# Twelve convolutions on eight 64x32 tiles, or six pairs of them on sixteen 32x32 tiles

**Trace summary.** One profiled execution on the slowest core, in us unless ns is written; L12 is line 12 of the kernel. 1 busy time (PEld: TensorE's weight loads), 2 busy tenths in 40 slices (PEclk: granted clock), 3 DMA queues, 4 the chain that ended last, 5 costly groups with the idle time before them and its releaser, 6 DMA issues.

```text
span 910.1 us, 27155 instructions; the slowest of 8 cores (899.6 to 910.1 us)
## 1 busy us (share of the span) xinstructions
PE 765.5 (84%) x11810; PEld 447.8 (49%) x11810; DVE 680.0 (75%) x1068; ACT 458.1 (50%) x714; POOL 317.6 (35%) x331
## 2 busy tenths in 40 slices
PE   0588694998998999898798979489999799989986
PEld 0256442464545646444465754246544464645444
DVE  4899668767777756699778984876767785678786
ACT  0687593635456443124568747454443644422562
POOL 0769967300144200014259705760013440001432
PEclk9999796999999999999899989799999999999999
DMA  8142440026642022784138100002555200266416
GB/s 253 53 129 49 99 146 0 7 70 147 147 115 61 1 47 66 204 229 124 36 107 244 46 2 0 1 1 68 121 138 147 71 1 2 68 142 160 113 37 183
DMA packets 58181, 82.72 MB, mean 91 GB/s; under 512 B 6864, under 2 KB 35280, under 8 KB 57040
## 3 DMA queue, kind: packets, MB, share of 16 engines
q1 hardware_dynamic: 58064, 80.99, 33.4%
HBM read 31.06 MB, written 13.11 MB: 49 GB/s over the span
## 4 chain that ended last, share of the span: by engine, by line
PE 58%; DVE 24%; issue 7%; ACT 4%; POOL 2%; DMA 2%; SPq 1%; DVEq 0%; POOLq 0%; ACTq 0%
PE PS L1643 15%; PE PS L1561 12%; DVE CT L1122 6%; PE PS L1670 4%; PE PS L1508 4%; PE PS L1741 3%; PE PS L1750 3%; PE PS L1585 2%; PE PS L1491 2%; PE PS L1475 2%; PE PS L1436 2%; DVE ST L1030 2%; PE PS L1628 2%; PE PS L1518 2%; DMA XN<-in_x 1%
## 5 line engine op out<-in xcount | busy, mean ns | idle before, releaser
L1643 PE MATMUL PS<-CT,CW 64*32 64x512 f16 x5760 | 181.3, 384 | 19.6 <-issue 10.9
L702 POOL TENSOR_TENSOR OQ<-OQ,DN 128x512 f32<-128x512 f32 x24 | 32.5, 1352 | 384.9 <-ACT DN L904 384.9
L1122 DVE COPY CT<-CT 32x2176 f16<-32x2176 f16 x192 | 152.2, 793 | 10.4 <-DMA CT<-QKV 4.4
L1643 PEld LDWEIGHTS PS<-CT,CW 64*32 64x32 f16 x5760 | 81.2, 93 | 91.5 <-issue 37.6
L1561 PE MATMUL PS<-XN,W 128*128 128x512 f16 x528 | 115.3, 379 | 4.5 <-DVE QKV L1132 3.5
L1132 DVE SCALAR_TENSOR_TENSOR QKV<-PS,QKV 128x512 f16<-128x512 f32 x96 | 65.3, 690 | 48.4 <-ACT QKV L871 48.4
L871 ACT ACTIVATE QKV<-PS 128x512 f16<-128x512 f32 x96 | 56.9, 597 | 72.1 <-PE PS L1561 67.6
L1561 PEld LDWEIGHTS PS<-XN,W 128*128 128x128 f16 x528 | 51.0, 98 | 68.4 <-DVE QKV L1132 5.1
L897 ACT ACTIVATE KTb<-PS 128x512 f32<-128x512 f32 x32 | 19.1, 595 | 90.8 <-PE PS L1585 90.8
L715 POOL TENSOR_TENSOR QAL_SPLIT<-QA,QAH_SPLIT 128x512 fp32r<-128x512 f32 x28 | 39.7, 1419 | 67.2 <-ACT QAH_SPLIT L932 67.2
L1491 PE MATMUL PS<-QS_SPLIT,PD 128*128 128x512 f32 x192 | 55.2, 427 | 7.1 <-ACT QS_SPLIT L801 4.2
(11 more groups left out here) (179 smaller groups left out, 1537.7 us busy)
## 6 DMA issues: line engine op xcount, KB each, us to landing
CT<-QKV SPq DMA_DIRECT2D x192, 144.5 KB, 2.8
X<-in_x SPq DMA_DIRECT2D x4, 2048.0 KB, 11.6
QA<-OQ SPq DMA_DIRECT2D x64, 128.0 KB, 3.1
out_y<-X SPq DMA_DIRECT2D x16, 512.0 KB, 4.4
CW<-wc_split SPq DMA_DIRECT2D x48, 160.0 KB, 3.3
XN<-in_x SPq DMA_DIRECT2D x14, 512.0 KB, 6.3
WPA<-in_wpa SPq DMA_DIRECT2D x16, 128.0 KB, 3.2
wc_split<-CW SPq DMA_DIRECT2D x24, 80.0 KB, 1.8
```

What stands on the lines that cost most here:

```text
L1122: V.tensor_copy(CT[to:to + 32, m, :, h, 0:NB * WP], CT[low:low + 32, m, :, h, WP:(NB + 1) * WP]).then_inc(s_cth, 1)
L1643: last = MM_(PS[32 * g:32 * g + 32, 2 * m + R, :].rearrange("p (b w) -> p b w", w=W), CW[64 * R:64 * R + 64, n % CWR, g % 2, a, dx, :], mv ...
```

**Timings so far.**

| before | |
|---|---|
| median of 3 runs | 909.95 us (908.44 to 937.53) |
| profiled execution, span of the slowest core | 910.1 us |
| PE busy | 765.5 us, 84% |
| DVE busy | 680.0 us, 75% |
| ACT busy | 458.1 us, 50% |
| POOL busy | 317.6 us, 35% |
| DMA moved | 82.72 MB, mean 91 GB/s |
| highest slice of the GB/s row | 253 GB/s |
| chain that ended last | PE 58%, DVE 24%, issue 7% |

**Task.**

```python
qkv = conv1x1(gn(x), w_qkv)                        # 256 -> 768 channels, 64x64 pixels
dw  = depthwise 5x5 (qkv, w_dw)                    # padding 2
agg = grouped 1x1 over 8 channels (dw, w_pw)       # 96 groups
t   = concat([qkv, agg]) as 64 heads of 3 x 8 channels
q, k, v = relu(t[:8]), relu(t[8:16]), t[16:]       # v with a column of ones behind it
kv  = k^T v                                        # 8 x 9 per head, over the 4096 pixels
out = (q kv)[:8] / ((q kv)[8] + 1e-15)             # the last column is the denominator
x  += bn(conv1x1(out, w_proj))
```

**Modification.** Two convolutions run at once on sixteen 32x32 tiles (row group g of the moving data is row y mod 4, column group x is one of two convolutions and one of two halves of the image). The shifted rows are no longer a copy: a wave reads the same `CT` one row block further (`w % 2`), which makes 30 waves of 16 matmuls per pair where a convolution had 15 terms of 8. A pair fills banks 0 to 3; ScalarE evicts two of them and VectorE two, and the next pair waits for both. The two pairs with q come first. Direct q is kept in place in the q planes of `QKV`. Denominators of four chunks are formed at once, 32 partitions each, inverted once, split in two fp32r parts and spread back to 128 partitions by a TensorE product in `spread`. Convolved q goes through DRAM (`q_d`). GpSimd no longer scales q; VectorE does all 16 scalings.

```diff
-QRING = 4
-OBANK = (0, 2, 6)
+OBANK = (0, 2, 4)
+TWINS = 6
+LAST = 4 * TWINS
+BATCHES = 4
+TAKEN = (0, 4, 1, 5, 2, 6, 3, 7)
+SPREAD = (7, 6, 5, 4)
...
-        CT = sb("CT", [P, 2, 2, 2, (NB + 1) * WP], F16)
-        CW = sb("CW", [P, CWR, 2, 2, TAPS, 32], F16)
+        CT = sb("CT", [P, TWO, TWO, 2 * (NB + 1) * WP], F16)
+        CW = sb("CW", [P, TWO, TWO, 2, 2, TAPS, 32], F16)
...
+            steps = {4: [("turn9", 0, 0), ("relu", 0, 0), ("relu", 1, 0)],
+                     5: [("dkv", DU - 1, 0), ("relu", 2, 0), ("relu", 3, 0)],
...
+                     8: [("weights", 0, 0), ("den", 0, 0)],
+                     9: [("parts", 0, 0)],
+                     10: [("back", 0, 0)],
+                     11: [("den", 1, 0)],
+                     12: [("parts", 1, 0)],
+                     13: [("back", 1, 0)],
+                     14: [("trans", 0, 0), ("trans", 0, 1)],
+                     15: [("trans", 0, 2), ("trans", 0, 3)],
+                     16: [("kv", 0, 0)],
+                     20: [("kv", 1, 0)],
...
+                     LAST: [("kv", 2, 0), ("trans", 3, 0), ("trans", 3, 1), ("average", 0, 0), ("sel", 2, 0), ("direct", 0, 0),
+                            ("trans", 3, 2), ("trans", 3, 3), ("p", 2, 0), ("high", 2, 0), ("low", 2, 0), ("direct", 1, 0),
+                            ("kv", 3, 0), ("direct", 2, 0), ("rstd", 0, 0), ("sel", 3, 0), ("den", 2, 0), ("p", 3, 0),
+                            ("parts", 2, 0)]}.get(s, [])
+        def twins(i):
+            return ((2, 2 * i), (2, 2 * i + 1)) if i < 2 else ((0, i - 2), (1, i - 2))
...
+            def conv_loads(pp, pair, i):
+                if i >= 2:
+                    sp.wait_ge(s_conv, pp * TWINS + i - 1)
...
+                for e, (ty, q) in enumerate(twins(i)):
+                    sp.dma_start(CT[:, i % 2, e, :], QKV[32 * q:32 * q + 32, ty, :, :, :, :].rearrange("c t h b w -> c t (h b w)")
+                                 ).then_inc(s_ct[i % 2], 16)
+            def gather(pp, i):
+                sp.wait_ge(s_eva, pp * TWINS + i + 1)
+                sp.wait_ge(s_evd, pp * TWINS + i + 1)
+                for e in range(TWO):
+                    for h in range(2):
+                        to = q_d[i, 32 * e:32 * e + 32, :].rearrange("(r c) (t h n) -> h c t r n", r=4, t=RB, h=2)[h]
+                        sp.dma_start(to, OQ[64 * e + 32 * h:64 * e + 32 * h + 32, :, :]).then_inc(s_qst, 16)
+                sp.wait_ge(s_qst, pp * 128 + 64 * (i + 1))
+                sp.dma_start(QA[64 * i:64 * i + 64, :, :].rearrange("p t n -> p (t n)"), q_d[i]).then_inc(s_qld, 16)
...
-            def shifted_rows(pp, n, h, low):
-                m = n % 2
-                to = {32: 0, 64: 96}[low]
-                dve.wait_ge((s_ct, s_cl)[h][m], (pp * (CONVS // 2) + n // 2 + 1) * 32)
-                V.tensor_copy(CT[to:to + 32, m, :, h, 0:NB * WP],
-                              CT[low:low + 32, m, :, h, WP:(NB + 1) * WP]).then_inc(s_cth, 1)
+            def evict(pp, i):          # DVE's half: banks 2 and 3; ACT's: banks 0 and 1
+                dve.wait_ge(s_conv, pp * TWINS + i + 1)
+                if i == 1:
+                    dve.wait_ge(s_qst, pp * 128 + 64)
+                if i >= 3:
+                    dve.wait_ge(s_at, pp * 16 + 4 * (i - 2))
...
+            def parts(pp, k):
+                V.tensor_copy(hi.bitcast(F32R), PS[:, 7, :]).then_inc(s_dhi, 1)
...
+                V.scalar_tensor_tensor(out=DW2[:, k % 2, :], in0=hi, scalar=const(MINUS), in1=PS[:, 7, :], op0=ALU.mult,
+                                       op1=ALU.add).then_inc(s_dw, 1)
+            def scaled(pp, k, q, bank):
+                dve.wait_ge(s_bc, pp * 16 + k + 1)
+                V.tensor_tensor(q, q, PS[:, bank, :], ALU.mult).then_inc(s_bm, 1)
...
+            def denominator(pp, k):
...
+                for x in range(4):
+                    q = direct_q(TAKEN[4 * k + x]) if k < 2 else attended(4 * (k - 2) + x)
+                    last = MM_(PS[32 * x:32 * x + 32, 7, :], (DMD if k < 2 else DMT)[:, :], q, start=True, stop=True)
+                last.then_inc(s_den, 1)
+            def spread(pp, k, x, bank):
+                pe.wait_ge(s_dw, pp * BATCHES + k + 1)
+                MM_(PS[:, bank, :], BCR[32 * x:32 * x + 32, :], DW2[32 * x:32 * x + 32, k % 2, :], start=True,
+                    stop=True).then_inc(s_bc, 1)
...
-                        for i in range(FIRST if ch else 0, len(TERMS) if ch else FIRST):
-                            a, b, dx = TERMS[i]
+                        if s % 4 == 0:
...
+                                pe.wait_ge(s_eva, pp * TWINS + i)
+                                pe.wait_ge(s_evd, pp * TWINS + i)
+                        for w in range(WAVES[s % 4], WAVES[s % 4 + 1]):     # WAVES = (0, 8, 16, 23, 30)
+                            a, b, dx = TERMS[w // 2]
                             for g in range(4):
-                                for R in range(2):
-                                    mv = CT[64 * R:64 * R + 64, m, g % 2, b, :].rearrange("p (b w) -> p b w", w=WP)
-                                    last = MM_(PS[32 * g:32 * g + 32, 2 * m + R, :].rearrange("p (b w) -> p b w", w=W),
-                                               CW[64 * R:64 * R + 64, n % CWR, g % 2, a, dx, :],
-                                               mv[:, g // 2 * HB8:(g // 2 + 1) * HB8, dx:dx + W],
-                                               start=(i == 0), stop=(i == len(TERMS) - 1))
-                        last.then_inc((s_convh, s_conv)[ch], 1)
+                                for x in range(4):
+                                    mv = CT[32 * g:32 * g + 32, i % 2, x // 2, :].rearrange("p (h b w) -> p h b w", h=2, w=WP)
+                                    at = HB8 * (x % 2) + w % 2
+                                    last = MM_(PS[32 * x:32 * x + 32, g, :].rearrange("p (b w) -> p b w", w=W),
+                                               CW[32 * g:32 * g + 32, i % 2, x // 2, w % 2, a, dx, :],
+                                               mv[:, b, at:at + HB8, dx:dx + W], start=(w == 0), stop=(w == WAVES[4] - 1),
+                                               tile_position=(32 * g, 32 * x))
```

More of the change, by code:

```diff
@@ L72 @@
 PROJ = 1.0 / (WS * XS1)
[L75 to L78, removed]
+CI, CONE, CG8, CM8, CBC, CSEL = (128 * j for j in range(6))
+CSA = CSEL + 128
+CROW = CSA + 32
+CMH = CROW + 32
+CSC = CMH + 32
+E_RMS, E_DEN, E_GN, L_XS0, L_RMS, MINUS, CNUM = range(7)
 def constants():
@@ L330, in two_layers @@
         s_pd = sem("s_pd")
[L331 to L335, removed]
-        s_conv = sem("s_conv")
-        s_ev = [sem(f"s_ev{j}") for j in range(TY)]
+        s_cw = [sem(f"s_cw{j}") for j in range(TWO)]
+        s_ct = [sem(f"s_ct{j}") for j in range(TWO)]
+        s_conv = sem("s_conv")
+        s_eva = sem("s_eva")
+        s_evd = sem("s_evd")
+        s_qst = sem("s_qst")
+        s_qld = sem("s_qld")
+        s_qf = sem("s_qf")
+        s_rl = sem("s_rl")
+        s_den = sem("s_den")
+        s_dln = sem("s_dln")
+        s_dex = sem("s_dex")
+        s_dhi = sem("s_dhi")
+        s_dw = sem("s_dw")
+        s_bc = sem("s_bc")
+        s_bm = sem("s_bm")
         s_at = sem("s_at")
-        s_ak = sem("s_ak")
-        s_av = sem("s_av")
+        s_ta = sem("s_ta")
+        s_td = sem("s_td")
         s_akv = sem("s_akv")
@@ L344, in two_layers @@
         s_kvs = sem("s_kvs")
+        s_dm = sem("s_dm")
         s_p = sem("s_p")
+        s_pah = sem("s_pah")
         s_pa = sem("s_pa")
+        s_pdh = sem("s_pdh")
         s_wpa = [sem(f"s_wpa{j}") for j in range(2)]
[L348 to L362, removed]
+        s_nh = sem("s_nh")
+        s_nl = sem("s_nl")
+        s_nu = sem("s_nu")
         s_fah = sem("s_fah")
[L364 to L367, removed]
+        s_falp = sem("s_falp")
+        s_fald = sem("s_fald")
         s_fo = sem("s_fo")
@@ L387, in slot_steps @@
         def slot_steps(s):
[L389 to L406, removed]
@@ L485, in _ @@
             for pair in range(PAIRS):
[L486 to L489, removed]
+                load(WPD[:, pair, :], wpd[pair], s_loadp)
             def residual(img, h):
@@ new lines, in _ @@
+                    conv_loads(pp, pair, 0)
+                    conv_loads(pp, pair, 1)
+                    output_weights(pp, pair, 0)
+                    output_weights(pp, pair, 1)
+                    for i in range(TWINS):
+                        if i + 2 < TWINS:
+                            conv_loads(pp, pair, i + 2)
+                        if i < 2:
+                            gather(pp, i)
+                        if i < QR4 and last_pair(img, pair):
+                            if i == 0:
@@ L569, in _ @@
                                 sp.wait_ge(s_pj, (pp + 1) * TY * NC + 1)
-                            raw(img + 1, RAW_SLOTS.index(n) // KT, RAW_SLOTS.index(n) % KT)
-                    output_weights(pp, pair, QUADS - 1)
-                    gather(pp, QUADS - 2)
```

(155 more changed lines are left out.)

606 lines of the change are left out of this document (243 added, 363 removed).

**Predicted.** TensorE was taken as the limit where the change acts, busy 73.3 of 78 us in pair 0's convolution slots. Terms +6 -15 -24 +17 +12 gave -4 us; with gains a little surer, 899 us, range 868 to 935.

**Effect.** The kernel takes 1200.0 us (median, 1194.2 to 1206.9) where it took 909.9: a ratio of 1.32, interval 1.314 to 1.326. The profiled execution has a span of 1205.1 us. Some executions of any kernel here fall in a slower state, in which the cores of one die show a lower granted clock and the time is some per cent longer, so ratios compare only executions outside it.

The account below looks back on a forecast made before the run.

Parts of the forecast that it names:

- sixteen can be issued in 175 ns, and I expect the wave to stay at about 229 to 245 ns: 0 to +12 us.: Convolutions: 720 waves, now of sixteen matmuls and weight loads, keep about their 229 ns each; 0 to +12 us, summed as +6.
- The way to the other side: Convolutions: sixteen tiles cost more in weight loads or issue, wave 290 ns, +44 us, about 945 us; slower by over 2%: 0.27.
- gains held surer than losses: Whole kernel: gains a little surer than losses, so the forecast was set at 899 us after a sum of -4 us.
- +3 us a stage, +12 us: Convolution stages: pair loads and q's DRAM detour, about 13 MB a stage from one queue, come partly late; +12 us.
- The output chunks keep their pace: Output chunks: their pace stays as before, so no time was added for them.
- The tail: Behind the last convolution stage: stays a serial chain of the same length, no time added.
- +17 us: Between convolution pairs: TensorE stands for evictions of all four banks, about 0.7 us net, 24 times; +17 us.
- -15 for the copies: Convolution stages: VectorE's shifted copies, 36.5 us a stage, are removed, freeing time in pair 0 and pair 1 stages; -15 us.
- -24 for the denominators: Each stage: sixteen denominator products become four batches and sixteen short spreads, 6 us less TensorE time a stage; -24 us.

**Why the prediction was wrong.**

**The main cause.** TensorE's instructions arrive in blocks of 256 through the DMA engines, and the change needs twice as many for the same work. The convolutions have 11520 pairs of matmul and weight load in place of 5760. In the trace a block of 128 pairs runs in 2.0 us; with no data in flight the next starts 3.7 us after its start, in which time one 16 KB packet of instructions is moved (four in 14.2 us), and with data in flight up to 7.8 us after. The waits with no visible cause before the convolutions went from 10.9 to 165 us. With eight 32x64 tiles a wave, so half the pairs at the same columns, the kernel took 1.15 times the kernel before instead of 1.32; with half the columns at the same pairs it stayed at 1206 us or more; and the kernel before with each matmul split in two went from 908.1 to 1038.0 us. The packets of instructions follow the pairs: 94 on the pages with 5760 pairs, 139 on those with 11520. With both cuts, half the pairs and hardly any data transfers in four of the six pairs of convolutions, the ratio was 1.054. The Trainium skill, "Runtime: NRT & Kernel Launch", section "Instruction fetch mechanics", says that the sequencer fetches blocks of 16 KiB, 256 instructions, over a DMA queue of its own: the trace agrees, with 4 packets, 0.07 MB together, in four blocks. The same section of the Trainium skill holds that the fetch is mostly hidden; here the measurement decides, 165 us are not.

**The failed step: "sixteen can be issued in 175 ns, and I expect the wave to stay at about 229 to 245 ns: 0 to +12 us."** It priced the issue of one pair, 11 ns, from a run of 64 small kv matmuls. That run lies within one block of 128, and so it shows the pace at which instructions in hand leave, which nearly held (2.02 us for 128 pairs is under 16 ns each), and nothing of the pace at which they arrive. A long run would have hinted at it: before, a wave of eight took 229 ns, so 128 pairs took 3.66 us, close to the 3.7 us that a block needs after the change. The kernel stood near the limit already, and the 10.9 us of issue waits on its page fit that. The term of 0 to +12 us came out at +223 us: busy and idle together, the convolutions' matmuls took 423.8 us where they took 200.9 (589 ns a wave where it was 279), partly because of the data and the clock, below. The convolution parts grew by 203 us.

**The way to the other side was named and mis-sized.** A wave of 290 ns from weight loads or issue was given as +44 us, as something that sixteen tiles cost in themselves. Inside a block they cost little (about 250 ns a wave), and the split matmuls on the old tiles stopped in the same way; the loss came from the arrival of the instructions, far beyond the range of 868 to 935 us. The forecast also leaned the wrong way before any of this: its terms sum to -4 us, or 906 us, and it took off 7 us more for gains held surer than losses.

**The loads: "+3 us a stage, +12 us", as loads that come late.** TensorE waited for no load of the convolutions by name; the loads held up the instructions. With the convolution loads of pairs 2 to 5 and the detour of q cut to almost nothing and all instructions kept, the kernel took 1100.7 us, 100 us less. Each pair of convolutions now queues about 1.5 MB (two loads of 578 KB and two of 160) where one convolution before queued 0.74 MB in smaller pieces (four of 144.5 KB and one of 160). The same loads reach back before the convolutions: the direct kv grew by 25 us, and TensorE waited 18.1 us of it for issue, where before it had no such wait. The DMA engines were 8 to 9% busy in that part before, and 70 to 78% after. The prediction had no term for it; that the loads are the cause here is read from the traces.

**The clock was left out.** The granted clock of the first convolution part went from 1.00 to 0.79, as TensorE stood idle for 44.8 of its 125.3 us before and between its blocks. A block at the lower of the two levels (granted clock 0.50) took 3.64 us, at the higher (1.00) 2.02. The clock is the likely reason for the 20 us by which TensorE's busy time in that part (80.5 us) lies above that with both cuts (60.1 us, at 0.97).

**"The output chunks keep their pace" failed: +50 us.** They took 97.0 us before and 146.9 after, and 144.2 with both cuts, so the arrival of instructions is not the cause. Of that time TensorE was busy 95.9 us before and 119.5 after, at a granted clock of 0.93 to 0.95 and then 0.78 to 0.84; idle it was 1.1 us before and 27.4 after. So about half of the loss is waiting, and half is longer work at the slower clock. For the waiting, the page and the timeline after show (VectorE and TensorE; start, us):

```profile
L1687 PE MATMUL PS<-Q_SPLIT,PA 128*128 128x512 f32 x192 | 66.7, 494 | 32.5 <-DVE Q_SPLIT L1249 21.0
```
```profile
365.27 1.41 DVE L1256 SCALAR_TENSOR_TENSOR X<-PS,VEC,X 128x512 f32<-128x512 f32 x2 [0.64 <-PE PS L1687]
...
367.11 0.69 DVE L1142 TENSOR_TENSOR QA<-QA,PS 128x512 f32<-128x512 f32 x1 [0.42 <-PE PS L1484]
...
367.71 1.49 DVE L1249 TENSOR_TENSOR Q_SPLIT<-QA,Q_SPLIT 128x512 fp32r<-128x512 f32 x1
...
369.35 2.90 PE L1687 MATMUL PS<-Q_SPLIT,PA 128*128 128x512 f32 x6 [2.28 <-DVE Q_SPLIT L1249]
...
372.28 1.41 DVE L1256 SCALAR_TENSOR_TENSOR X<-PS,VEC,X 128x512 f32<-128x512 f32 x2 [3.08 <-PE PS L1687]
```

The output of a chunk, the scaling of the next and its low part follow one another on VectorE, and TensorE waits 2.28 us for the last; then its products run at the lower clock (0.50), 2.90 us where the same six take 1.67 a chunk later (0.99). Before, the scaling of convolved q was done ahead of the chunks, 24 of its 32 steps on GpSimd among the convolutions, and a chunk found it ready. That this ring through VectorE causes the waits is read from the trace; no run took it apart. The tail (+19 us) was said to keep its length: inversion, split, spread and scaling of the last denominators now stand in it one after another.

**What held.** The gains seem real, if nothing shows each of them alone. With the instructions nearly there in time (both cuts), the convolution parts take 259.8 us against 306.4, 47 us less. TensorE waits 12.2 us for evictions there, near the +17 us that the prediction gave them. It had -15 for the copies, -24 for the denominators and +17 for the evictions, -22 together; as the two cuts also change the tiles and the loads, the comparison is rough. VectorE's busy time fell by 149 us, but TensorE had waited only 8.4 us for its copies by name, so they were not what held the kernel.

**What to carry to other kernels.**

Count instructions as a resource: before splitting matmuls into more, smaller tiles, compare the longest steady run in the trace with the time that 256 instructions of TensorE take to arrive (here 3.7 us, so 29 ns a pair of matmul and weight load). A pace near it, with "issue" as the releaser, means that more tiles a wave can cost time even when the array would be free; here, by an estimate from those 3.7 us, a wave of sixteen does not go below about 16 x 29 = 464 ns for long. Data transfers in flight slow that supply further (up to 7.8 us a block), and the granted clock fell with the idle time (1.00 to 0.79 in the first convolution part), so the loss is larger than the waits say.

**What the runs showed of the hardware that was not expected.**

- Instructions of TensorE come as 16 KB packets on the core's DMA engines, one at a time 3.5 to 3.7 us apart in a quiet stretch (5 GB/s), which is below the pace at which it can use them (2.0 us a block).
- Other DMA traffic delays them: blocks up to 7.8 us apart with loads of 578 KB in flight; without most of the traffic the kernel took 100 us less.
- The matmuls on sixteen tiles of 32x32, each with its weight load, start under 16 ns apart, and as fast with 256 columns (1.99 us for 128) as with 512 (2.02 us). The Trainium skill, "TensorE: Matmul & The Clock Gate", section "Measured speedup vs the span model", gives about 4 ns a tile as the overhead of its issue; here, with a weight load for every matmul, 128 pairs took 2.02 us, of which the last takes 0.38 (the median of these matmuls), so 12.9 ns a pair. For such streams the measurement decides.
